# Broadcasting nine id lists to 128 partitions: one run of 9 KB a partition in place of nine of 1 KB

**Trace summary.** One profiled execution on the slowest core, in us unless ns is written; L12 is line 12 of the kernel. 1 busy time (PEld: TensorE's weight loads), 2 busy tenths in 40 slices (PEclk: granted clock), 3 DMA queues, 4 the chain that ended last, 5 costly groups with the idle time before them and its releaser, 6 DMA issues.

```text
span 437.9 us, 14262 instructions
## 1 busy us (share of the span) xinstructions
PE 338.7 (77%) x5982; PEld 303.4 (69%) x5982; DVE 231.5 (53%) x907; ACT 212.2 (48%) x431; POOL 297.9 (68%) x308
## 2 busy tenths in 40 slices
PE   0071784798969898998843799799989789899778
PEld 0061683698859776987733798598869777897665
DVE  0290995497248623965431482487439544860430
ACT  1121746536573538434830136834584268436832
POOL 6777687777777777777777506777777777777020
PEclk9997798699998989999966599989999999999999
DMA  3748415265224522372227401236226922221000
GB/s 73 254 153 269 183 36 161 63 82 133 53 59 82 141 53 56 72 136 65 57 70 82 126 0 45 57 78 139 58 54 71 145 62 58 54 64 52 8 9 4
DMA packets 23740, 37.40 MB, mean 85 GB/s; under 512 B 6616, under 2 KB 17440, under 8 KB 23680
## 3 DMA queue, kind: packets, MB, share of 16 engines
q0 software_dynamic: 9600, 19.33, 15.7%
q10 hardware_dynamic: 10416, 10.75, 15.6%
q1 hardware_dynamic: 3664, 6.43, 4.2%
HBM read 35.61 MB, written 0.01 MB: 81 GB/s over the span
## 4 chain that ended last, share of the span: by engine, by line
PE 48%; SPq 12%; ACT 12%; DMA 11%; issue 11%; DVE 4%; ACTq 0%; DVEq 0%
SPq L280 12%; PE fill_ps L431 11%; PE fill_ps L433 10%; ACT et L544 9%; PE pair_ps L492 9%; PE mlp_ps L443 9%; PE mlp_ps L469 7%; DMA hot_ids<-ids_hot_d 4%; DMA work<-tbl_d 4%; DMA work<-dense_d 2%; DVE work L329 2%; DMA work<-work 1%; ACT work L329 1%; PE fill_ps L457 1%; DVE one_hot L638 1%
## 5 line engine op out<-in xcount | busy, mean ns | idle before, releaser
L394 POOL DMA_INDIRECT rows<-tbl_d,index x222 | 215.9, 973 | 82.3 <-issue 67.0
L431 PE MATMUL fill_ps<-one_hot,table_hi 128*128 128x256 f32 x610 | 159.6, 299 | 54.0 <-DVE table_lo L616 24.5
L431 PEld LDWEIGHTS fill_ps<-one_hot,table_hi 128*128 128x128 f32 x610 | 125.4, 206 | 56.4 <-issue 43.3
L433 PE MATMUL fill_ps<-one_hot,table_lo 128*128 128x256 f32 x610 | 157.1, 295 | 0.0
L638 DVE TENSOR_SCALAR one_hot<-hot_ids 128x256 fp32r<-128x256 f32 x610 | 137.3, 301 | 26.2 <-PE fill_ps L433 25.3
L329 DVE COPY work<-pair_ps 26x112 f32<-26x112 f32 (+1 forms) x256 | 66.0, 258 | 117.8 <-PE pair_ps L492 114.7
L433 PEld LDWEIGHTS fill_ps<-one_hot,table_lo 128*128 128x128 f32 x610 | 125.5, 206 | 0.0
L394 POOL DMA_INDIRECT rows<-tbl_d,ids_sb x72 | 78.1, 1084 | 26.4 <-issue 21.3
L552 ACT COPY et<-fill_ps 128x512 f32<-128x512 f32 (+1 forms) x37 | 42.5, 1148 | 106.5 <-PE fill_ps L433 102.6
L544 ACT COPY et<-fill_ps 128x512 f32<-128x512 f32 (+2 forms) x80 | 78.9, 1183 | 3.0 <-PE fill_ps L417 2.9
L492 PE MATMUL pair_ps<-et 128*26 128x26 f32 x4096 | 55.3, 196 | 29.9 <-issue 16.1
(11 more groups left out here) (24 smaller groups left out, 63.3 us busy)
## 6 DMA issues: line engine op xcount, KB each, us to landing
hot_ids<-ids_hot_d ACTq DMA_DIRECT2D x8, 1152.0 KB
rows<-tbl_d,index POOLq DMA_INDIRECT x222
work<-tbl_d SPq DMA_DIRECT2D x4, 512.0 KB, 18.5
work<-tbl_d SPq DMA_DIRECT2D x3, 640.0 KB, 16.4
rows<-tbl_d,ids_sb POOLq DMA_INDIRECT x72
w_sb<-w_d ACTq DMA_DIRECT2D x1, 768.0 KB, 4.8
w_sb<-tbl_d SPq DMA_DIRECT2D x1, 640.0 KB, 17.3
w_sb<-tbl_d SPq DMA_DIRECT2D x1, 512.0 KB, 17.9
```

The costliest lines, as they stand in the source:

```text
L394: nc.gpsimd.indirect_dma_start(out=rows[:, t, c, :], out_offset=None, in_=tables[f], in_offset=bass.IndirectOffsetOnAxis(ap=numbers[:, f:f ...
L431: nc.tensor.matmul(to, table_hi[0:HOT_ROWS, CHUNK_AT[k] + c, :], hot, start=(c == 0), stop=False)
L433: last = nc.tensor.matmul(to, table_lo[0:HOT_ROWS, CHUNK_AT[k] + c, :], hot, start=False, stop=(c == HOT_CHUNKS[k] - 1))
```

**Old kernel.**

| | us |
|---|---|
| median of 3 runs (lowest, highest) | 441.77 (441.11, 443.19) |
| the profiled execution, its own time | 439.78 |
| its span, first to last instruction | 437.9 |
| PE busy | 338.7 (77%) |
| PE weight loads busy | 303.4 (69%) |
| GpSimd busy | 297.9 (68%) |
| DVE busy | 231.5 (53%) |
| ACT busy | 212.2 (48%) |
| mean granted TensorE clock | 0.934 of 2.4 GHz |

**Computes.**

```python
e = jnp.stack([tbl_0[ids[:, 0]], ..., tbl_26[ids[:, 26]]], axis=1)
z = einsum('bfd,bgd->bfg', e, e)[:, TRIL_I, TRIL_J]
h = jnp.concatenate([z, dense_ctx], axis=1)
h = jnp.maximum(h @ W_top1 + b_top1, 0.0)
h = jnp.maximum(h @ W_top2 + b_top2, 0.0)
y = h @ W_top3
```

**Patch.** The host lays the ids of the hot features out by group: [group, feature, 256 ids] in place of [feature, group, 256 ids]. Those of a group then lie in 9 KB next to each other, and the read of a group takes for each partition one run of 2304 ids, written to the same place as before.

```diff
--- before.py
+++ after.py
@@ -314,8 +314,8 @@
 
         def load_hot_ids(engine, i, h):
 
-            engine.dma_start(hot_ids[0:HOT_ROWS, h, :, :],
-                             ids_hot[:, bass.ds(i * COLS, COLS)].partition_broadcast(HOT_ROWS)
+            engine.dma_start(hot_ids[0:HOT_ROWS, h, :, :].rearrange("p k c -> p (k c)"),
+                             ids_hot[bass.ds(i * (N_HOT * COLS), N_HOT * COLS)].partition_broadcast(HOT_ROWS)
                              ).then_inc(hot_ids_in[h], 16)
 
         def move_pairs(engine, i, bank, strips, moved, copy):
@@ -702,7 +702,7 @@
         return columns.reshape(P, TILES, n).transpose(2, 1, 0).reshape(n, BATCH)
 
     ids_np = np.asarray(inputs["ids"])
-    hot_np = by_tile(ids_np[:, HOT])
+    hot_np = by_tile(ids_np[:, HOT]).reshape(N_HOT, GROUPS, COLS).transpose(1, 0, 2).reshape(-1)
     ids = dram("ids_d", ids_np.reshape(P, TILES * FEATURES))
     ids_hot = dram("ids_hot_d", hot_np)
     tables = []
```

**Effect.** Faster: a run takes 4.1% less time than it did.

The changed kernel takes 424.75 us in the median of four runs (423.04 to 425.41), the kernel before beside it 442.48: a ratio of 0.959, with a 95% interval of 0.953 to 0.964. The forecast was 421.8, range 408 to 438, faster with 0.82. The profiled execution took 424.18 with a span of 422.3, 15.6 less than before (forecast: 20.0 less, 417.9).

A forecast was written before the change was run, and what follows sets the result against it. GpSimd's gathers were to bound the changed kernel: last gather ending at 404.30 - 18.0 = 386.3, landing at 388.4, plus a 29.5 us tail, 417.9. That is 20.0 below the span, so 441.8 - 20.0 = 421.8 us; range 408 to 438.

The forecast's parts named there:

- The size and its bound: Whole kernel: GpSimd's gathers decide the end at 417.9, 20.0 below the span; median 421.8.
- PE's larger gain: PE alone would come to 406.7 from 437.9; 11 us of its gain come to nothing behind GpSimd.
- the sum: End of kernel: last gather ends at 386.3, lands at 388.4, then 29.5 us from tile 1's transposes: 417.9.
- The stall in group 4: PE's 10.3 us stall, read as look-up code waiting behind hot ids, goes whole; GpSimd's 14.96 us wait goes too.
- Is the shut-out a matter of run count?: Hot-id reads: other queues stand behind the descriptor list, 72 an engine now, 8 after, so they get in.
- shuts the other queues out: Each of the eight hot-id reads was said to shut the other DMA queues out for some 12 us.
- The rows that I set against it: Weights in 1 and 2 KB runs moved at 218 GB/s: 1 KB runs not slow as such, common source maybe.
- rival 1: Hot-id reads: the common source is the limit and the shut-out stays, no change at 441.8; chance 0.12.
- No queue is passed: The change as a whole: issues, waits and order stay, no wait is added; no cost counted.
- The first group: DVE's first tables 11 us ahead, 36th gather still at 49.58, tile 1's transposes 17.8 us earlier, near 54.
- the long gather after 55.20: One GpSimd gather of 5.39 us against some 1 us of neighbours; kept in the sum, without it -4.4.
- a cold clock: Tail of the kernel, when PE has waited: a bound of 0 to +3 us.

The follow-up runs named there:

- h1: Kernel before with the change in the reads of groups 2 to 7 alone: 425.61 us, ratio 0.958.
- h2: Kernel before with the change in the first two reads alone: 432.38 us, ratio 0.975.
- f1: Kernel before with padded SBUF places for the hot ids alone, source rows still 8 KB apart: 443.02 us, ratio 1.004.
- h4: Kernel before with nine hot features in every group, six gathers fewer, more look-ups for PE: 445.01 us, ratio 1.007.
- e1: Against the kernel before: a group's ids together in HBM, but padded SBUF places keep 1152 runs of 1 KB a read: 421.04 us, ratio 0.959.
- f2: Kernel before with each feature's row of ids in HBM padded from 8 to 9 KB, nothing else: 420.49 us, ratio 0.955.
- f3: Kernel before, rows still 8 KB apart, but each partition reads its own copy in HBM: 419.77 us, ratio 0.951.
- h3: Changed kernel with ACT waiting for the first ids before it issues the first hot read: 419.60 us, ratio 0.944 to the kernel before.
- e3: Changed kernel with 9 KB runs read from each partition's own copy in HBM: 423.67 us, ratio 0.963 to the kernel before.
- e4: Against the kernel before: runs of 3 KB, hot_ids in three padded parts, DVE localising in four instructions instead of two: 419.23 us, ratio 0.954.

**Why the prediction was right, and where it wasn't.**

**The size and its bound: right in the main.** GpSimd's gathers set the pace, and I had put this before PE's larger gain. The last gather began at 387.88; the sum had 385.4. But the sum lets the end wait for the last gather, and there it was PE: it waited for rows for the last time until 344.68 (3.90 us, tile 1 of group 6), and the chain is PE's from there on. The two came within 1.5 us of each other.

**The stall in group 4: right.** It was taken whole, 10.3, and is gone; h1 and h2 put it on the later reads. Of the 15.5 us by which GpSimd's last gather came earlier, 14.7 are the one wait at group 4. That isn't the stall's work alone: h2, with the stall and the early start, has 5.9 of it left, and h1, with neither, has none. Why PE stood is argued and not shown, but five traces agree: in the kernel before, f1, h2 and h4 the gathers' queue filled again and a packet of q8, which carries instructions, followed, 2 to 3 us before PE went on (before: between 241.5 and 242.0, and PE at 243.89). In the changed kernel such a packet came between 223.0 and 223.5, and PE's look-ups went on past 225.9 without a gap. No run moved that fetch alone.

**The step "Is the shut-out a matter of run count?": wrong.** I answered that the queues stand behind a long list of descriptors, 72 an engine. e1 and f2 have that list and shut nobody out (136 and 119 packets of the gathers in 5 us of a read). The runs put the place of the runs in HBM there: common to all partitions and 8 KB apart, 82 GB/s and no gather; 9 KB apart, 230. The reading that each read "shuts the other queues out" was also too strong for the first one, where q1 moved 144 packets. The rows that I set against it (1 KB runs at 218 GB/s) were the better guide, and rival 1 had half of the cause, the source. But rival 1's consequence was wrong as well, because the change moved the runs together at the same time. The forecast held because both explanations give a fast read for this change, not because mine was true: that part is luck.
The Trainium skill ("DMA: Bandwidth & Descriptors", Specifications) asks for 512 B for line rate; f2's read of 1 KB runs at 230 GB/s, beside 210 for 9 KB, doesn't speak against it. Its rule that an engine takes turns between queues ("Queues, rings and completion order") lets it drain a whole packet first, typically 9 to 17 descriptors and at most 64. The profile's packets are single runs. In f1's 5 us each engine took 25 of them in a row from one queue (398 / 16), in the earlier trace rows 58 over 12 us: more than is typical, less than the ceiling. So the traces don't refute the rule as flatly as the prediction says; f2 and f3, with the same runs, let the others in.

**Not in the sum: the first ids.** "No queue is passed" was said of order alone. A small transfer beside runs of 9 KB lands later: +3.8 at the first gather, and h3 took it back by letting the ids go first.

**The first group: mis-sized.** The 36th gather was to begin at 49.58 as before and began at 58.20. 3.8 are the first ids. The other 4.9 are slower gathers, (58.20 - 6.86) / 35 = 1.47 us each in place of (49.58 - 3.10) / 35 = 1.33. What they ran beside is seen in GpSimd's group L394 in two stretches of the kernel before, with DVE busy (19.6 to 32.8) and with DVE idle (33.5 to 42.5), and then in the changed kernel, where DVE worked without a pause (22.4 to 42.4); busy, mean ns of one:

```profile
L394 POOL DMA_INDIRECT rows<-tbl_d,ids_sb x10 | 11.2, 1120 | 3.0 <-issue 3.0
```

```profile
L394 POOL DMA_INDIRECT rows<-tbl_d,ids_sb x7 | 6.6, 943 | 2.1 <-issue 2.1
```

```profile
L394 POOL DMA_INDIRECT rows<-tbl_d,ids_sb x13 | 17.1, 1313 | 4.0 <-issue 4.0
```

943 ns became 1120 beside DVE's work and 1313 in the changed kernel. DVE's pauses had been GpSimd's fast stretches; filling them took back what the start had gained.
The traces say which of DVE's instructions it is. Rows of the changed kernel, DVE's and GpSimd's:

```profile
28.93 1.47 DVE L616 TENSOR_TENSOR table_lo<-work,table_hi 128x1280 fp32r<-128x1280 f32 x1
30.32 2.34 DVE L638 TENSOR_SCALAR one_hot<-hot_ids 128x256 fp32r<-128x256 f32 x10
```

```profile
29.19 2.02 POOL L394 DMA_INDIRECT rows<-tbl_d,ids_sb  x1 [0.30 <-issue]
31.52 1.02 POOL L394 DMA_INDIRECT rows<-tbl_d,ids_sb  x1 [0.31 <-issue]
```

A gather that begins while DVE makes a low part (L616) ends 0.8 us after that instruction, whatever is left of it: so for all eight in the changed kernel (30.40 and 31.21 above), and for every such gather in the traces of the other 13 kernels (0.80 to 0.85). Beside one-hots (L638) a gather takes some 1.02, beside the localising (L626) up to 1.6 (h3). Eight such gathers cost 5.8 us over 0.94 each here and five 1.7 in the kernel before; that is 4.1 of the 4.9.
Against that stands the long gather after 55.20, 5.39, which I had kept. It was beside DVE's work too: it ends at 60.59, and DVE's unbroken run of L638, L616, L638 and a memset (L669) at 60.58; in f1, h1 and h4 the two ends are as close. In the changed kernel DVE was past that work, and no such gather is there. So two misses nearly cancelled, and that is luck: +3.8 and +4.9 up to the 36th gather, -1.1 and -4.5 in the 36th and 37th, -0.6 after them, 2.5 in all. By the 38th gather both kernels are level, at 60.89 and 60.70: up to there the early start was worth nothing to GpSimd.
The Trainium skill ("SBUF — State Buffer", "SBUF: two separate sides") says that some DVE operations lock GpSimd out of a shared pair of ports while it writes descriptors. The rows of L616 agree with such a lock; that the ports are its cause no run here shows.

**The sum closed.** 422.3 - 417.9 = 4.4: the last gather 2.5 later, PE 1.5 later than its landing at tile 1 of group 7 (392.42 - 388.82 is 3.6, not 2.1), and a tail of 29.9 in place of 29.5. That PE was late there falls under the bound for a cold clock, "0 to +3". After its wait of 3.90 us for rows PE ran at a granted clock of 0.76 from 344.68 to 357.68, and the look-ups of the last group then took 18.2 us at 0.92 (so partly at 1.2 GHz), where they had taken 16.9 at 1.00. The changed kernel's row (busy us of PE, PEld, DVE, ACT, POOL; clock, DMA, GB/s):

```profile
357.70:376.00 18.30, 18.30 (x146) 18.30 (x143) 14.75 (x64) 5.61 (x11) 14.04 (x15) 0.92 0.24 60
```

**What to carry to other kernels.**

When one HBM source is broadcast to all partitions, look at the distance between its runs before their length: in this kernel a kilobyte of padding did what the new layout did, and cost the first small transfer nothing (first gather at 2.82). Look for queues that have no row, or hardly one, while a transfer runs; what it costs is what they carry, here gathers, tables and, as far as the traces suggest, instructions. And when a serial queue is the next bound, ask what it runs beside: filling another engine's idle time can slow it down.

**What the runs showed of the hardware.**

- One source read by all 128 partitions in runs of 1 KB exactly 8 KB apart: 78 to 86 GB/s (before, f1); 9 KB apart: 230 (f2); 1 KB apart: 224 (e1). With own copies 8 KB apart: 234 (f3). Whether other distances than 8 KB do this wasn't tried.
- While the slow read ran, no packet of the gathers began in 12 us, nor one of SP's copies in the 5 us of f1. It isn't a full stop: 144 packets of the tables began in the same 12 us, and 6 to 35 of the gathers in 13 us of the read at group 4 (before, f1). Beside the fast reads both queues moved, whatever the number of runs.
- 13.5 KB landed in 5.8 us beside runs of 9 KB (changed kernel), in 4.6 beside 9 KB from own copies (e3), in 1.8 to 2.1 beside runs of 1 or 3 KB (before, e1, e4, f2, f3) or ahead of the read (h3).
- One indirect gather's issue on GpSimd took 0.94 us with DVE idle (the very first 1.16), some 1.02 beside one-hots (L638), and up to 2.24 (e4) when it began during a subtraction of two inputs in SBUF (L616 of the changed kernel): in the first period of all 14 kernels it then ended 0.80 to 0.85 us after the subtraction.
